# Attention passes: node work in chunks of two node tiles, its parts in fixed places of two steps, and one table tile in each step

## The chip, the cores and the metric

The kernel runs as one program on one core of one Trainium2 chip. The metric is the device time of one launch, in microseconds (us). The program before takes 4193.66 us (median of three runs, 4191.10 to 4195.27). Engines are named as in the profile: PE is TensorE's matmul, PEld its weight load, DVE is VectorE, ACT is ScalarE, POOL is GpSimd and SP is SyncE.

## The reference

A graph network over 3125 nodes with 128 features and 53125 edges, sorted by destination. Four blocks follow each other; the fourth, with three attention layers, is the one that matters here. Cut to it:

```python
for l in range(3):
    ht = jnp.einsum('nd,rdo->nro', h, W_rel[l])            # 16 relations
    h_rel = jax.ops.segment_sum(ht[src, etype], dst, num_segments=n)
    h_rel = h_rel + h @ W_loop[l] + b_rel[l]
    z = (h @ W_gat[l]).reshape(n, H, DH)                   # 4 heads of 32
    e = jax.nn.leaky_relu(el[src] + er[dst], 0.2)          # el, er: z times attn_l, attn_r, summed per head
    m = jax.ops.segment_max(e, dst, num_segments=n)
    ex = jnp.exp(e - m[dst])
    denom = jax.ops.segment_sum(ex, dst, num_segments=n)
    h_gat = jax.ops.segment_sum((ex / denom[dst])[:, :, None] * z[src], dst, num_segments=n)
    hc = jnp.concatenate([h_rel, h_gat.reshape(n, D) + b_gat[l]], axis=1) @ W_fuse + b_fuse
    if l == 0:
        hc = hc * jax.nn.sigmoid(jnp.concatenate([hc, avg], axis=1) @ W_gate + b_gate)
    h = jax.nn.relu(hc)
```

The output is the block's input plus the last h.

## The kernel before, in words

Three attention passes (0, 1 and 2), one for each layer, end the program; they begin at about 2320 us. Nodes lie in 25 tiles of 128. A pass has two kinds of work.

Edge work. 104 groups of 512 edges, four groups to a step, so 26 steps (0 to 25) in a pass. POOL gathers the rows of each source node (`indirect_dma_start`, L1554) into a ring of eight groups. In a step, DVE adds the two scores (L1903 to L1907; this document counts a step from the start of its L1907), PE turns them (L1650), DVE scans for the maxima (L1913, L1914), ACT takes the exponential (L1789), PE turns it back (L1661, L1663), DVE scales the rows (L1893) and builds the one-hot matrices of the next step (L1871), PE multiplies (`multiply`, L1619 to L1621) and DVE adds the sums to the accumulators (`add`, L1883 to L1888). PE multiplies for the groups 2 and 3 of the step before, then for 0 and 1 of its own; then it turns the next step's one-hot matrices (`turn_hot`, L1631), ACT copies them (L1776, L1772), and PE looks up the destinations' scores (`look_up`, L1642). The next step's L1903 on DVE waits for that.

Node work. As soon as the accumulators of some node tiles are complete, they go through a chain: *take* (DVE copies the denominators, L1982), *den* (PE spreads them over a head, L1725; DVE takes the maximum, the reciprocal and the products, L1986 to L1990), *fuse* (three matmuls on PE, L1730 to L1732, and one activation on ACT), in pass 0 also *gate* (matmul L1735, a sigmoid on ACT, L1845, two operations on DVE, L1994 and L1995), in pass 2 *out* (PE turns it, DVE adds x, SP stores). `CS` lists the chunks: five of four tiles, one of two and one of three. In passes 0 and 1 each finished node tile is then made into rows of the next pass's table (a *table tile*): four matmuls of 512 columns (`quarter`, L1704), four copies on ACT (L1813), the scores (L1709, L1818), a store of 2.1 MB that ACT issues (L1825), and a *split* of the scores on DVE (L1971 to L1975).

`attend_plan` lays the node work into the steps: one kind of the chain in a step (den, then fuse, then gate), and one table tile in a step as soon as one waits. On DVE the chain's part stands at the end of the step, in front of the next step's L1903; on PE it stands behind the multiply of group 3 of the step before. What has no place in the 26 steps is done behind them in `tail`. By the plan, pass 0 makes table tiles 0 to 15 in steps 9 to 24 and has nine in the tail; pass 1 makes 0 to 16 in steps 8 to 25 (step 24 has none) and has eight in the tail. Pass 2 makes none.

Every engine runs its own instructions in the order in which they are written, and waits on semaphores. `n_steps` is 26, `RING` 4.

Of the kernel before, what the change touches and what calls it, by code (L numbers as in the profile page):

```python
# [48 lines left out]
DEEP = 3  # L49
QUEUES = 16  # L50
# [1344 lines left out]
def attend_plan(l):  # L1395

    chain_of = ["den", "fuse"] + ["gate"] * (l == 0) + ["out"] * (l == LAYERS - 1)  # L1400
    with_tiles, n_steps = l < LAYERS - 1, NG // RING

    def tiles_of(q):
        return list(range(CS[q][0], CS[q][0] + CS[q][1])) if with_tiles else []

    kinds, takes, tiles, splits = ([[] for _ in range(n_steps + 1)] for _ in range(4))
    pending, waiting = [(kind, q) for q in range(len(CS)) for kind in chain_of], []
    for step in range(n_steps):
# [4 lines left out]
        if pending:  # L1413
            kind, q = pending[0]
            first = -(-(ready_after(CS[q]) - 1) // RING) + 1
            if kind != "den" or step >= first:
                pending.pop(0)
                if kind == "den":
                    takes[step - 1].append(("take", q))
                kinds[step].append((kind, q))  # L1420
                if kind == chain_of[-1]:
                    waiting += tiles_of(q)

    def drain(split, pending, waiting):
        order = list(split)
        while pending or waiting:
            if pending:
                kind, q = pending.pop(0)
                order += [("take", q)] * (kind == "den") + [(kind, q)]
                if kind == chain_of[-1]:  # L1430
                    waiting += tiles_of(q)
            if waiting:
                t = waiting.pop(0)
                order += [("tile", t), ("split", t)]
        return order

    tail = drain(splits[n_steps], pending, waiting)
    redo = drain([], [(kind, q) for q in range(len(CS)) for kind in chain_of], [])
    return kinds, takes, tiles, splits, tail, redo


def attend_layer(nc, n, l, table, er_table, table_next, er_next, flag_table, x_table, w_rel, ht, ht_next, out):
# [15 lines left out]
    kinds, takes, tiles, splits, tail, redo = attend_plan(l)  # L1458
    n_steps = NG // RING
    with Phase(nc, f"att{l}") as ph:  # L1460
# [55 lines left out]
        def now(table_of, i, p):  # L1516
            return table_of[2 * i + p] if 2 * i + p < n_steps else []
# [26 lines left out]
        with nc.Block() as block:  # L1544
# [13 lines left out]
            def _(sp):  # L1558
# [11 lines left out]
                def store(kind, q):  # L1570
# [4 lines left out]
                    elif kind == "out":  # L1575
                        i, c = times.next(kind), CS[q]
                        sp.wait_ge(x_new, i + 1)
                        full = min(c[1], N // P - c[0])
                        sp.dma_start(rows(out, (c[0], full)), o[:, 0:full, :]).then_inc(stored, 16)
# [10 lines left out]
                for part in both:  # L1590
                    with part.only(sp):
                        first, stop = part.first * 2, part.stop * 2
                        load(first)
                        for st in range(first, stop):
                            if st + 1 < stop:
                                load(st + 1)
                            for kind, q in now(splits, st // 2, st % 2) + now(kinds, st // 2, st % 2):
                                store(kind, q)
                        for kind, q in redo if part.extra else tail:
                            store(kind, q)  # L1600
                        if last:
                            sp.wait_ge(stored, 16 * (times.of["out"] + times.of["rest"]))
# [4 lines left out]
            def _(pe):  # L1607
# [37 lines left out]
                def step(i, p, first, final):  # L1645
                    new_tiles = now(tiles, i, p)
# [20 lines left out]
                    for kind, q in now(kinds, i, p):  # L1667
                        node(kind, q)
# [459 lines left out]
```

## Time and profile before

| | |
|---|---|
| median of three runs | 4193.66 us |
| the profiled execution's own time | 4194.75 us |
| its span, first to last instruction | 4192.4 us |
| PE busy | 2701.6 us (64%) |
| DVE busy | 2290.5 us (55%) |
| ACT busy | 866.1 us (21%) |
| POOL busy | 2783.8 us (66%) |
| mean granted PE clock | 0.814 |

The profile was taken in one execution of its own, 1.09 us over the median. Between the span and that execution's time lie 2.35 us outside the first and the last instruction. The busy shares are means over parts of the program with different limits; the change touches only the three attention passes, from 2320 us on. Time is therefore read step by step there: how long a step takes, and which engine comes last at its end.

### The profile page before, as it was taken

The page shows a single profiled execution, that of the slowest core. Times are in us where ns is not written, and L with a number is a line of the kernel's source. Part 1 is how long each engine was busy: PE and PEld are TensorE (multiplying, and loading weights), DVE is VectorE, ACT ScalarE, POOL GpSimd, SP SyncE. Part 2 cuts the span into 40 slices and gives each one's busy share as a digit, 9 for nine tenths or more (in the row PEclk, how much of TensorE's full clock was granted, in tenths as well). Part 3 has the DMA queues.
Part 4 walks back from the last instruction along what each step waited for, and adds up shares of the span by engine and source line. Part 5 has one row for each costly group of instructions (what it writes and reads, how often), then busy time and mean ns, then how long its engine had stood idle before and what let it go on. Part 6 is the DMA issues. An engine that isn't in the chain of part 4 may idle for free. (4 is left out here: it accounts for less than half of the span.)

```text
span 4192.4 us, 51351 instructions
## 1 busy us (share of the span) xinstructions
PE 2701.6 (64%) x15601; PEld 2089.4 (50%) x15601; DVE 2290.5 (55%) x5882; ACT 866.1 (21%) x1429; POOL 2783.8 (66%) x2930
## 2 busy tenths in 40 slices
PE   2565555656656666455665578887478877477776
PEld 2555543444434454333442566664366655366665
DVE  4233335444445545223334677874577776477776
ACT  1000010000000110111123234444224444322221
POOL 2777757777767777477773777771577773477773
PEclk8777777787778888667667789999789999778888
DMA  3222211222212222124435446664446664544442
GB/s 99 53 55 58 56 46 51 55 58 56 56 47 58 58 58 63 38 67 128 129 108 201 124 110 194 197 204 192 136 109 187 205 205 170 176 110 111 109 110 64
DMA packets 212183, 451.68 MB, mean 108 GB/s; under 512 B 110466, under 2 KB 130482, under 8 KB 202236
## 3 DMA queue, kind: packets, MB, share of 16 engines
q0 software_dynamic: 113152, 261.74, 24.3%
q10 hardware_dynamic: 14788, 106.26, 6.6%
q1 hardware_dynamic: 83926, 79.92, 5.8%
q8 instruction: 143, 2.34, 0.2%
q14 instruction: 174, 1.42, 0.1%
HBM read 277.80 MB, written 169.90 MB: 107 GB/s over the span
## 5 line engine op out<-in xcount | busy, mean ns | idle before, releaser
L1554 POOL DMA_INDIRECT att_g<-g_table,c_i x1248 | 1203.8, 965 | 690.8 <-issue 368.0
L663 POOL DMA_INDIRECT conv_g<-h_table,c_src x832 | 788.0, 947 | 299.7 <-issue 238.9
L696 PE MATMUL conv_sums<-conv_oh,conv_g 128*128 128x256 f32 x1664 | 569.0, 502 | 405.4 <-DMA conv_g<-h_table,c_src 378.0
L696 PEld LDWEIGHTS conv_sums<-conv_oh,conv_g 128*128 128x128 f32 x1664 | 396.1, 249 | 575.3 <-DMA conv_g<-h_table,c_src 479.4
L1619 PE MATMUL att_ps<-att_oh,att_g 128*128 128x128 f32 x2496 | 606.3, 328 | 63.0 <-DVE acc L1888 46.2
L1620 PE MATMUL att_ps<-att_oh,att_g 128*128 128x128 f32 x2496 | 529.2, 297 | 0.0
L663 POOL DMA_INDIRECT mean_g<-h_table,c_src x416 | 394.9, 949 | 173.8 <-issue 164.0
L1619 PEld LDWEIGHTS att_ps<-att_oh,att_g 128*128 128x128 f32 x2496 | 433.0, 214 | 145.0 <-issue 119.4
L663 POOL DMA_INDIRECT rel_g<-m_table,c_i x416 | 394.0, 947 | 162.8 <-issue 161.0
L1620 PEld LDWEIGHTS att_ps<-att_oh,att_g 128*128 128x128 f32 x2496 | 426.9, 214 | 0.0
L698 PE MATMUL mean_sums<-mean_oh,mean_g 128*128 128x128 f32 x832 | 222.1, 359 | 217.4 <-DMA mean_g<-h_table,c_src 206.9
L710 DVE TENSOR_TENSOR acc<-acc,conv_sums 128x256 f32 x208 | 87.7, 421 | 466.9 <-PE conv_sums L696 466.9
L698 PE MATMUL rel_sums<-rel_oh,rel_g 128*64 128x128 f32 x832 | 173.2, 380 | 219.8 <-DMA rel_g<-m_table,c_i 168.3
L698 PEld LDWEIGHTS mean_sums<-mean_oh,mean_g 128*128 128x128 f32 x832 | 171.4, 255 | 240.8 <-DMA mean_g<-h_table,c_src 230.0
L1621 PE MATMUL att_ps<-att_ohb,att_exd 128*128 128x128 bf16 x1248 | 289.9, 232 | 0.0
L683 DVE TENSOR_SCALAR conv_oh<-conv_iota,c_dstl,c_u 128x128 f32<-128x128 f32 x832 | 283.2, 405 | 0.5
L698 PEld LDWEIGHTS rel_sums<-rel_oh,rel_g 128*64 128x64 f32 x832 | 140.5, 196 | 256.9 <-DMA rel_g<-m_table,c_i 181.7
L710 DVE TENSOR_TENSOR acc<-acc,mean_sums 128x256 f32 x104 | 43.9, 422 | 346.6 <-PE mean_sums L700 346.4
L1893 DVE TENSOR_TENSOR att_g<-att_g,att_ps_w 128x512 f32<-128x512 f32 x312 | 214.3, 687 | 8.9 <-PE att_ps_w L1663 8.3
L1772 ACT COPY att_oht<-att_ps_turn 128x512 bf16<-128x512 bf16 x312 | 182.5, 585 | 161.2 <-PE att_ps_turn L1631 161.1
L700 PE MATMUL mean_sums<-mean_oh,ones 128*128 128x128 f32 x832 | 210.9, 346 | 0.0
L1776 ACT CAST att_ohb<-att_oh 128x512 bf16<-128x512 f32 x312 | 192.0, 621 | 77.4 <-DVE att_oh L1871 75.7
(319 smaller groups left out, 4230.3 us busy)
## 6 DMA issues: line engine op xcount, KB each, us to landing
g_table<-att_st ACTq DMA_DIRECT2D x24, 2080.0 KB
g_table<-x ACTq DMA_DIRECT2D x24, 2080.0 KB
g_table<-rel_st SPq DMA_DIRECT2D x12, 2080.0 KB
g_table<-acc SPq DMA_DIRECT2D x12, 2080.0 KB, 8.7
att_g<-g_table,c_i POOLq DMA_INDIRECT x1248, 2.8
conv_g<-h_table,c_src POOLq DMA_INDIRECT x832
mean_g<-h_table,c_src POOLq DMA_INDIRECT x416
rel_g<-m_table,c_i POOLq DMA_INDIRECT x416
```

What stands on the lines that cost most here:

```text
L663: pool.indirect_dma_start(self.g[:, b, j, :], None, self.table, bass.IndirectOffsetOnAxis(ap=self.idx[:, t:t + 1], axis=0)).then_inc(part. ...
L683: v.tensor_scalar(self.oh[:, k, j, 1, :], self.iota, self.n.c_dstl[:, t:t + 1], self.n.c_u[:, t:t + 1], ALU.is_equal, ALU.mult)
L696: ins = mm(self.ps[:, s, 0:2 * WIN], self.g[:, b, j, :], self.oh[:, k, j, :, :].rearrange("p a w -> p (a w)"), start=first, stop=last)
L698: ins = mm(self.ps[0:self.feats, s, 0:WIN], self.g[:, b, j, :], self.oh[:, k, j, 0, :], start=first, stop=last, skip_group_check=True)
L700: ins = mm(self.ps[:, s, WIN:2 * WIN], self.n.ones[:, :], self.oh[:, k, j, 0, :], start=False, stop=last, skip_group_check=True)
L1554: pool.indirect_dma_start(g[:, k, j, :], None, table, bass.IndirectOffsetOnAxis(ap=n.c_i16[:, t:t + 1], axis=0)).then_inc(part.got[k], 16)
L1619: nc.tensor.matmul(ps[:, s % SUMS, 0:WIN], g[:, k, j, 0:D], oh[:, k, j, :], start=j == 0, stop=j == TPG - 1, skip_group_check=True)
L1620: nc.tensor.matmul(ps[:, s % SUMS, WIN:2 * WIN], g[:, k, j, D:2 * D], oh[:, k, j, :], start=False, stop=j == TPG - 1, skip_group_check=True)
L1621: mm = nc.tensor.matmul(ps[:, s % SUMS, 2 * WIN:3 * WIN], exd[:, p, s, j, :, :].rearrange("p h d -> p (h d)"), ohb[:, k, j, :], start=Fals ...
L1772: nc.scalar.copy(oht[:, s, :, :], ps_t[:, :, :]).then_inc(hot_t, 1)
L1776: nc.scalar.copy(ohb[:, RING * p + s, :, :], oh[:, RING * p + s, :, :]).then_inc(half_hot, 1)
L1893: v.tensor_tensor(z, z, w, ALU.mult).then_inc(scaled, 1)
```

## The change

A chunk of the chain now has two node tiles (`PAIR`), the last three. A chain takes two steps. In the first, called A here, DVE does *take* at the step's start and *den* at its end (PE spreads the denominators early, behind the first quarter of the table tile). In the second, B, PE and ACT do *fuse* and, in pass 0, *gate* (in pass 2 *out*). What DVE still has to do (*late*) opens the step behind B. A chain begins in every second step, so that at most one table tile is made in each step. By the new plan, chains begin in steps 4, 6, 8, 10, 12, 14, 16, 18, 21, 23 and 25. Table tiles 0 to 15 are made in steps 6 to 21, 16 to 18 in steps 23 to 25, and six (19 to 24) are left for the tail, in both passes 0 and 1. The sigmoid and the exponential stand in different table sets, so each gate brings two `ACT_TABLE_LOAD`.

```diff
+PAIR = 2
 def attend_plan(l):
-    chain_of = ["den", "fuse"] + ["gate"] * (l == 0) + ["out"] * (l == LAYERS - 1)
+    closing = {0: ["gate", "late"], LAYERS - 1: ["out", "late"]}.get(l, [])
+    chains, tiles, splits = ([None] * (n_steps + 1) for _ in range(3))
+    for step in range(1, n_steps):
+        if step >= 2 and chains[step - 2] and with_tiles:
+            waiting += list(range(chains[step - 2][0], sum(chains[step - 2])))
         if waiting:
-            t = waiting.pop(0)
-            tiles[step].append(t)
-            splits[step + 1].append(("split", t))
+            tiles[step] = waiting.pop(0)
+            splits[step + 1] = tiles[step]
+        if t + PAIR <= NTABLE and not chains[step - 1] and RING * (step - 1) + 1 >= ready_after((t, PAIR)):
+            chains[step] = (t, PAIR)
...
@@ PE, step
                     for t in new_tiles:
                         quarter(t, 0)
+                    for c in begun:
+                        node("den", c)
                     if not first:
                         multiply(*before(i, p), 2)
...
                         multiply(*before(i, p), 3)
-                    for kind, q in now(kinds, i, p):
-                        node(kind, q)
+                    for c in chain:
+                        node("fuse", c)
                     for t in new_tiles:
                         quarter(t, 1)
                     multiply(i, p, 0)
                     for t in new_tiles:
                         quarter(t, 2)
+                    for c in chain:
+                        for kind in closing:
+                            node(kind, c)
...
@@ ACT, look_up
                             for t in new_tiles:
                                 keep_quarter(t, 2)
+                            for c in chain:
+                                node("gate", c)
...
@@ DVE, step
+                    for c in now(chains, i, p, 2):
+                        node("late", c)
+                    for c in now(chains, i, p):
+                        dve.wait_ge(added, i * 8 + (4 * p + 1))
+                        node("take", c)
...
                     add(i, p, 0)
-                    nodes = now(kinds, i, p) + now(splits, i, p) + now(takes, i, p)
-                    if any(kind in ("take", "den") for kind, q in nodes):
+                    for c in now(chains, i, p):
                         dve.wait_ge(added, i * 8 + (4 * p + 1 + RING))
-                    for kind, q in nodes:
-                        node(kind, q)
+                        node("den", c)
+                    for t in now(splits, i, p):
+                        node("split", t)
```

Line numbers of the changed kernel are some 20 to 30 higher: L1907 there is L1938, L1725 is L1747, L1704 is L1726, L1845 is L1871, L1986 is L2017.

DVE in pass 0, the end of a step that has a den and a table tile, up to the next step's scores. Before:

```order
L1888 TENSOR_TENSOR acc<-acc,att_ps 128x3x128
L1986 TENSOR_SCALAR att_d<-att_fb 128x512
L1988 RECIPROCAL att_d<-att_d 128x512
L1989 COPY att_rel_v<-acc 128x512
L1990 TENSOR_TENSOR att_rt<-acc,att_d 128x512
L1971 CAST att_er_parts<-att_er_new 128x4
```

The same place now, step A, and the start of the next A (behind B), where `late` and the take stand in front of the scores:

```order
L1914 TENSOR_TENSOR acc<-acc,att_ps 128x3x128
L2017 TENSOR_SCALAR att_d<-att_fb 128x256
L2019 RECIPROCAL att_d<-att_d 128x256
L2020 COPY att_rel_v<-acc 128x256
L2021 TENSOR_TENSOR att_rt<-acc,att_d 128x256
L2002 CAST att_er_parts<-att_er_new 128x4
```

```order
L2006 CAST att_er_parts<-att_er_rest 128x4
L2025 TENSOR_TENSOR att_d<-att_d,att_rt 128x256
L2026 TENSOR_SCALAR ht_second<-att_d 128x256
L2013 COPY att_d<-acc 128x256
L1934 TENSOR_REDUCE att_er<-att_ps_w 128x64
```

The den works on 256 columns in place of 512, and the gate's two products and the take have moved in front of a step's first instruction.

PE, where the denominators are spread (`att_fb<-att_d`). Before, behind the multiply of group 3; now, behind the turning of the scores and the first quarter of the table tile:

```order
L1621 MATMUL att_ps<-att_ohb,att_exd 128x128
L1725 MATMUL att_fb<-att_d,same_head 128x512
L1704 MATMUL att_fb<-att_wrel,ht_second 128x512
L1619 MATMUL att_ps<-att_oh,att_g 128x128
```

```order
L1666 MATMUL att_ps_x<-ident,att_x_v 16x128 x4
L1726 MATMUL att_fb<-att_wrel,ht_second 128x512
L1747 MATMUL att_fb<-att_d,same_head 128x256
L1635 MATMUL att_ps<-att_oh,att_g 128x128
```

The spread stands earlier in the step and is half as wide.

ACT in pass 0, in a step with a gate. Before:

```order
L1791 ACTIVATE att_fac<-att_diff 128x8
L1845 ACT_TABLE_LOAD
L1845 ACTIVATE att_d<-att_fb,att_gbias 128x512
L1813 COPY x<-att_fb 128x4x128
L1776 CAST att_ohb<-att_oh 128x512
L1813 COPY x<-att_fb 128x4x128
L1776 CAST att_ohb<-att_oh 128x512
L1772 COPY att_oht<-att_ps_turn 128x512
```

Now, step B:

```order
L1815 ACTIVATE att_fac<-att_diff 128x8
L1862 ACTIVATE att_rt<-att_fb,att_fbias 128x256
L1839 COPY x<-att_fb 128x4x128
L1798 CAST att_ohb<-att_oh 128x512
L1839 COPY x<-att_fb 128x4x128
L1871 ACT_TABLE_LOAD
L1871 ACTIVATE att_d<-att_fb,att_gbias 128x256
L1798 CAST att_ohb<-att_oh 128x512
L1794 COPY att_oht<-att_ps_turn 128x512
```

The fuse's activation and the gate's sigmoid now stand in one step, and the load of the sigmoid's table has moved in between the first two casts of the one-hot matrices.

## Rows read from the trace of the kernel before

**Rows 1.** Cores: span, and mean granted clock as a share of full speed.

```profile
core 0: 4192.4 us, clock 0.814
```

**Rows 2.** Stretches: from:to, length, busy us PE, PEld, DVE, ACT, POOL; clock, DMA, GB/s.

```profile
2323.80:2857.43 533.63, 411.99 (x3218) 328.23 (x3218) 410.18 (x1075) 215.10 (x362) 385.19 (x398) 0.93 0.56 164
2323.80:2445.86 122.06, 82.42 (x692) 71.86 (x692) 87.05 (x226) 32.57 (x60) 92.50 (x98) 0.85 0.42 111
2982.02:3514.44 532.42, 407.95 (x3210) 325.76 (x3210) 407.33 (x1072) 204.03 (x351) 383.57 (x398) 0.93 0.57 169
4146.96:4192.40 45.44, 26.54 (x155) 20.45 (x155) 23.49 (x55) 1.89 (x4) 0.00 (x0) 0.81 0.05 14
```

**Rows 3.** Stretches: steps 13 to 16 of pass 1.

```profile
3253.89:3274.13 20.24, 16.12 (x132) 12.64 (x132) 15.89 (x46) 9.46 (x17) 15.37 (x17) 1.00 0.72 218
3274.13:3297.03 22.90, 16.80 (x134) 12.99 (x134) 20.62 (x49) 11.13 (x18) 17.42 (x19) 1.00 0.65 203
3297.03:3319.50 22.47, 19.95 (x138) 14.67 (x138) 15.66 (x45) 8.69 (x16) 14.42 (x16) 0.92 0.62 189
3319.50:3340.78 21.28, 17.71 (x132) 13.63 (x132) 15.36 (x44) 9.46 (x17) 13.58 (x15) 0.92 0.63 194
```

**Rows 4.** Timeline, DVE: start us, us, engine, line, operation, tiles, [idle before <-releaser].

```profile
3273.48 0.36 DVE L1903 TENSOR_REDUCE att_er<-att_ps_w 128x64 f32<-128x192 f32 x1 [2.31 <-PE att_ps_w L1642]
...
3289.98 0.69 DVE L1986 TENSOR_SCALAR att_d<-att_fb 128x512 f32<-128x512 f32 x1
...
3294.56 0.69 DVE L1990 TENSOR_TENSOR att_rt<-acc,att_d 128x512 f32<-128x512 f32 x1
...
3296.37 0.36 DVE L1903 TENSOR_REDUCE att_er<-att_ps_w 128x64 f32<-128x192 f32 x1
```

**Rows 5.** Timeline, PE, steps 13 and 15 of pass 1.

```profile
3267.11 0.46 PE L1619 MATMUL att_ps<-att_oh,att_g 128*128 128x128 f32 x2 [0.44 <-DVE acc L1888]
...
3305.70 1.08 PE L1730 MATMUL att_fb<-ht_second,att_wfold 128*128 128x512 f32 x2
...
3308.33 1.02 PE L1704 MATMUL att_fb<-att_wrel,ht 128*128 128x512 f32 x2
```

**Rows 6.** Stretches: steps 6 (den) and 9 (take alone) of pass 2.

```profile
3749.37:3771.20 21.83, 15.62 (x124) 13.28 (x124) 19.78 (x43) 5.43 (x10) 16.64 (x18) 0.81 0.42 108
3811.73:3831.91 20.18, 14.13 (x122) 12.35 (x122) 15.40 (x40) 5.43 (x10) 15.31 (x16) 0.92 0.43 111
```

**Rows 7.** Timeline, DVE, a den over 256 columns, tail of pass 2.

```profile
4166.86 0.29 DVE L1982 COPY att_d<-acc 128x256 f32<-128x256 f32 x1
4168.02 0.42 DVE L1986 TENSOR_SCALAR att_d<-att_fb 128x256 f32<-128x256 f32 x1 [0.86 <-PE att_fb L1725]
...
4170.59 0.43 DVE L1990 TENSOR_TENSOR att_rt<-acc,att_d 128x256 f32<-128x256 f32 x1
```

**Rows 8.** Timeline, PE, a fuse over 256 columns, tail of pass 0.

```profile
2884.10 0.59 PE L1730 MATMUL att_fb<-ht,att_wfold 128*128 128x256 f32 x2
...
2884.97 0.59 PE L1732 MATMUL att_fb<-att_rt,wfuse 128*128 128x256 f32 x2
```

**Rows 9.** Timeline, PE, first quarter of the table tile in step 16 of pass 1.

```profile
3321.11 1.82 PE L1704 MATMUL att_fb<-att_wrel,ht 128*128 128x512 f32 x2 [0.73 <-ACT att_er_new L1821]
```

**Rows 10.** Timeline, ACT, the gate of step 12 of pass 0.

```profile
2584.97 1.28 ACT L1845 ACT_TABLE_LOAD   x1
2586.27 0.69 ACT L1845 ACTIVATE att_d<-att_fb,att_gbias 128x512 f32<-128x512 f32 x1
```

**Rows 11.** Timeline, ACT's DMA issues, tails of passes 0 and 1.

```profile
2946.72 0.33 ACTq L1825 DMA_DIRECT2D g_table<-att_st  x1
...
3543.85 0.33 ACTq L1825 DMA_DIRECT2D g_table<-x  x1
...
3558.68 0.33 ACTq L1825 DMA_DIRECT2D g_table<-x  x1
...
3591.01 0.93 ACTq L1825 DMA_DIRECT2D g_table<-att_st  x2
```

More of the change, by code:

```diff
@@ L1424, in drain @@
[L1424 to L1431, printed above, removed]
-            if waiting:
[L1433 to L1437, printed above, removed]
@@ L1438, in attend_plan, with whole, tiles_of @@
-    redo = drain([], [(kind, q) for q in range(len(CS)) for kind in chain_of], [])
-    return kinds, takes, tiles, splits, tail, redo
+    closing = {0: ["gate", "late"], LAYERS - 1: ["out", "late"]}.get(l, [])
+    chains, tiles, splits = ([None] * (n_steps + 1) for _ in range(3))
+    t, waiting, chunks = 0, [], []
+    def whole(c):
+        return [(kind, c) for kind in ["take", "den", "fuse"] + closing]
+    def tiles_of(c):
+        return [(kind, u) for u in range(c[0], c[0] + c[1]) for kind in ("tile", "split")] if with_tiles else []
@@ new lines, in attend_plan, with with_tile @@
+    done, begun = chains[n_steps - 2], chains[n_steps - 1]
+    tail = [("late", done)] if done and closing else []
+    if splits[n_steps] is not None:
+        tail.append(("split", splits[n_steps]))
+    splits[n_steps] = None
+    waiting = [("tile", u) for u in waiting] + (tiles_of(done)[::2] if done else [])
+    def with_tile(items):
+        for item in items:
+            tail.append(item)
+            if waiting:
+                tail.extend([waiting[0], ("split", waiting.pop(0)[1])])
@@ L1442, in attend_layer @@
+    if begun:
+        with_tile(whole(begun)[2:])
+        waiting += tiles_of(begun)[::2]
+    if t < NTABLE:
+        with_tile(whole(chunks[-1]))
+        waiting += tiles_of(chunks[-1])[::2]
+    while waiting:
+        tail.extend([waiting[0], ("split", waiting.pop(0)[1])])
+    redo = []
+    for c in CS:
+        redo += whole(c) + tiles_of(c)
+    splits[n_steps] = None
+    return chains, tiles, splits, tail, redo, chunks
 def attend_layer(nc, n, l, table, er_table, table_next, er_next, flag_table, x_table, w_rel, ht, ht_next, out):
@@ L1457, in attend_layer @@
     gating, last = l == 0, l == LAYERS - 1
-    kinds, takes, tiles, splits, tail, redo = attend_plan(l)
+    closing = ["gate"] * gating + ["out"] * last
+    chains, tiles, splits, tail, redo, chunks = attend_plan(l)
     n_steps = NG // RING
@@ L1645, in step @@
                 def step(i, p, first, final):
-                    new_tiles = now(tiles, i, p)
+                    new_tiles, begun, chain = now(tiles, i, p), now(chains, i, p), now(chains, i, p, 1)
                     pe.wait_ge(x_ready, i * 2 + (p + 2))
@@ L1711, in node @@
                 def node(kind, q):
-                    if kind in ("take", "split"):
+                    if kind in ("take", "split", "late"):
                         return
@@ L1791, in step @@
                     nc.scalar.activation(fac[:, p, :, :], diff[:, p, :, :], ACT.Exp).then_inc(fac_ready, 1)
-                    for kind, q in now(kinds, i, p):
-                        node(kind, q)
+                    for c in chain:
+                        node("fuse", c)
                     for t in new_tiles:
@@ L1798, in step @@
                             keep_quarter(t, 2)
+                        for c in chain:
+                            node("gate", c)
                     else:
-                        look_up(*after(i, p), new_tiles)
+                        look_up(*after(i, p), new_tiles, chain)
                     for t in new_tiles:
@@ L1976, in node @@
                         return
-                    if kind in ("tile", "fuse"):
+                    if kind not in ("take", "den", "late"):
                         return
-                    i, c = times.next(kind), CS[q]
+                    i, c = times.next(kind), q
                     w = c[1] * P
```

65 lines of the change are left out of this document (29 added, 36 removed).

## The prediction

> **What bounds the kernel now.** The span is 4192.4 us at a mean granted clock of 0.814 [rows 1]. Only the attention passes change, so the page's busy shares say little, and I cut the trace at the starts of L1907. The stretches by pass come first: the 25 steps up to the start of step 25 take 533.63 us in pass 0 and 532.42 us in pass 1; the first six steps, which hold no chain but one take, are 122.06 of them [rows 2]. Then the stretches by step, pass 1. Step 13 has a table tile and no den or fuse: 20.24 us. Step 14 has the same and a den over 512 columns: 22.90. Step 15 has a fuse: 22.47. Step 16 has neither, yet takes 21.28, and its granted clock is 0.92 against 1.00 [rows 3].
>
> What ends a step is the next L1903 on DVE. In step 13 it starts 19.59 us after the step did, and DVE sat idle 2.31 us before it, waiting for PE's look-up. In step 14 it has no idle time before it: DVE goes from the den (3289.98 to 3295.25, so 5.27 us) through the split straight into it [rows 4]. A den costs what does not fit into DVE's idle slot: DVE bounds that step. A fuse costs PE time. In step 13 PE waits 0.44 us for DVE's sums before the multiply of group 1; in step 15 the fuse takes 3305.70 to 3308.33, that is 2.63 us [rows 5]. 20.24 + 2.63 - 0.44 = 22.43, and 22.47 is measured. So a step is a loop through DVE, PE and ACT with a floor of about 20.2 us, 0.44 us of slack on PE and 2 to 3 us on DVE. POOL is no bound: it is busy 14 to 15 of 21 to 22 us in steps 15 and 16 [rows 3]. Pass 2 has no table tiles and so more slack on PE, but its den steps are also longer: 21.83 against 20.18 [rows 6].
>
> **Step A, den.** The den over 256 columns runs from 4168.02 to 4171.02, 3.00 us in place of 5.27 [rows 7]. Step 14 less 2.27 is 20.63; this holds while PE's look-up ends earlier, as it does in step 13 (19.59 + 0.65 = 20.24). PE's spread of the denominators moves ahead of the multiply of group 2. There PE next waits for ACT's exponential, so I cost it at nothing; without that cover it is a third of a fuse of 256 columns, 0.43 us. That fuse takes 2884.10 to 2884.97 and one more 0.43: 1.30 us [rows 8]. The take and, in pass 0, the gate's two products move to a step's start. DVE is idle there after a B, since the split of about 1.0 us is all that stands in that slot: nothing, and at worst their own 1 us.
>
> **Step B, fuse and gate.** In pass 1: 20.24 + 1.30 - 0.44 = 21.10. In pass 0 the gate's matmul adds 0.43 on PE, and ACT must do 1.28 us of table load and a sigmoid between two casts, in front of the copy that the second `turn_hot` waits for. The multiply of group 1 covers most of that. Laying ACT's queue out by its 0.6 us operations I get 0.45 us uncovered: 22.0. The bounds of this unknown are 0 and 1.75 us (nothing covered), over eight steps 0 and 14 us; I take the low side because ACT has idle time there.
>
> **The clock.** Step 16 shows what a low stretch costs: its first quarter takes 1.82 us for two matmuls [rows 9], where PE had been idle just before, and the step is 1.04 us longer than step 13 [rows 3]. PE is idle at every step's start, and longest behind a den, where DVE is late. This gets rarer behind a shorter den. I add 0.2 us to each A and each B: A 20.8, B 21.3 in pass 1 and 22.2 in pass 0.
>
> **The loops.** I keep the first six steps at 122.1: the chain that is now in steps 4 and 5 has no table tile beside it. Then come nine A and eight B with a table tile, step 20 with a table tile alone (20.5) and step 22 without one (20.3).
> Pass 0: 122.1 + 9 x 20.8 + 8 x 22.2 + 40.8 = 527.7, which is 5.9 less than 533.6.
> Pass 1: 122.1 + 187.2 + 8 x 21.3 + 40.8 = 520.5, 11.9 less than 532.4.
> Pass 2: five den steps lose 21.83 - 20.18 = 1.65 each; a den of 256 fits the slot: 8.3 less.
> Loops: 26.1 us less, although three table tiles more in pass 0 and two in pass 1 are made in them.
>
> **The tables.** Gates in the loop go from five to ten, with a sigmoid's and an exponential's table load each. The row shows 1.28 us for a load, and the sigmoid starts 0.02 us behind its end [rows 10]. The exponential's load comes before a wait for DVE and is covered. The Trainium skill, page "ScalarE: Activation LUTs", section "What ACT_TABLE_LOAD costs", adds a drain of about 1.38 us to each switch; by it the eight B steps of pass 0 would be some 11 us longer together. The row has no room for a drain behind the load, so I give the rule little weight.
>
> **The tails.** Behind the loop a table tile costs a cadence: from 3558.68 to 3591.01 five stores are issued, 6.47 us each [rows 11]. In pass 1 the first tile of the tail goes out 29.4 us after step 25 began (3543.85 - 3514.44) and the last at 76.6. Now six tiles in place of eight. The first at 29.4 again, the next two at 35.9 and 42.3. The last chunk's den on DVE (some 4 us for 384 columns, behind the split of the second tile) ends near 42, its fuse and relu near 45; I let the fourth tile follow at about 50.7, so 63.6 for the last: 13 less. If the chain were hidden it would be 61.7; if the split waits for the small store before it, 66. In pass 0 the last store goes at 2946.72, 89.3 after step 25 began. Now 29.4, then a gate with its load in front of the second tile (+2.5), and the last chunk's fuse and gate in front of the fourth: last store at 68 to 71, I take 69.5: 20 less. In pass 2, 45.44 us from step 25 to the end [rows 2], the take and den of chunk 20 leave the tail: 4166.86 to 4171.02 [rows 7], 4.2 us, of which I count 4. Tails: 37 us less.
>
> **Sum.** 26.1 + 37 = 63.1 off 4194.75, the profiled execution's own time (span 4192.4 [rows 1] and 2.35 around it), gives 4131.7; that execution was 1.1 over the median, so I say 4131 for the median.
>
> **Rivals.**
> 1. *Every step begins at the low clock.* PE idles at every step's start, which speaks for it; steps 13 and 14 at 1.00 speak against. Then A is 20.63 + 1.04 = 21.7, B 22.1 in pass 1 and 23.0 in pass 0: loops 542 and 535, so 8 and 3 us longer than before, pass 2 8 less, tails 37 less: 4159.
> 2. *The drain of the page decides.* 11 us on the forecast: 4142. The row of the gate speaks against it.
> 3. *Everything fits the slots.* All steps from 6 at 20.24: 122.1 + 19 x 20.24 = 506.7, 27 and 26 less, with 8 and 37: 4096. Against it: the sums for A and B reproduce two measured steps, and leave 0.4 and 0.9 us over.
> 4. *Slower: PE at the low clock through the table steps.* Passes 0 and 1 have 18 table steps each from step 6 on, and PE has 16.1 us of work at 1.00 in such a step [rows 3], with more of it now in B. Were the clock there down to the whole run's 0.814 [rows 1], PE would need 16.1 / 0.814 - 16.1 = 3.7 us more in each, hardly covered: 36 x 3.7 = 133 over the forecast, 4263. It turns slower than before where a table step gains more than 63 / 36 = 1.75 us, a clock below about 0.90. Against it: the loops with table tiles held 0.92 to 1.00, and gaps shrink.
> That the change does not do what it says is no rival: the order of the instructions has the halved den and 19 tiles in the loop.
>
> **Chances.** Forecast, 4131 with a range of its own of 4114 to 4148: 0.66. Rival 1 0.13, rival 2 0.05, rival 3 0.10, rival 4 0.04, and 0.02 for an end near 4194 by mishaps that offset it. The range 4104 to 4163 leaves out rival 4, that remainder and part of rival 3. About 0.2% (8 us) is what a measurement can tell from no change: faster 0.94, the same 0.02, slower 0.04.
>
> **What would show it.** Right: A steps at 20.6 to 21.0 with DVE's L1903 behind the split without idle time or nearly so, B steps at 21.1 to 21.5 in pass 1 and about 22 in pass 0, pass 2's steps all near 20.2, six stores in each tail. Last stores 63 to 64 us (pass 1) and 68 to 71 us (pass 0) after step 25 began. The slack on DVE is wrong if pass 2's A steps exceed 20.3. The table loads are mis-sized if B in pass 0 is over 1.5 us longer than in pass 1. The forecast as a whole is wrong if the granted clock in steps 6 to 24 falls under 0.90, or if POOL's gathers come last before L1903.

## The result, and the profile after

| | before | after |
|---|---|---|
| median | 4192.38 us (4186.31 to 4195.27) | 4155.98 us (4153.03 to 4158.17) |
| ratio, 95% interval | | 0.9913, 0.9897 to 0.9929 |
| forecast of the ratio (4131 of 4193.66) | | 0.985 |

The changed kernel is faster by 36.4 us; 63 were forecast. The direction held; the size did not. 4156 lies in the wider range of 4104 to 4163, but outside the forecast's own, 4114 to 4148. The mean clock is as before [rows 1]:

```profile
core 0: 4155.8 us, clock 0.815
```

First the three loops (steps 0 to 24), the first six steps of pass 0, and pass 2 from step 25 to its end, as in [rows 2]; the columns are the same.

```profile
2323.80:2862.82 539.02, 428.37 (x3290) 344.92 (x3290) 418.56 (x1122) 239.33 (x396) 384.81 (x398) 0.92 0.57 171
2323.80:2445.13 121.33, 88.35 (x702) 77.90 (x702) 90.16 (x233) 34.83 (x63) 92.06 (x96) 0.81 0.42 110
2970.62:3500.68 530.06, 415.86 (x3270) 336.74 (x3270) 412.78 (x1103) 211.01 (x367) 385.68 (x398) 0.93 0.58 174
3600.68:4112.94 512.26, 385.90 (x3110) 339.40 (x3110) 400.96 (x1027) 140.44 (x260) 386.73 (x398) 0.82 0.43 111
4112.94:4155.80 42.86, 24.81 (x151) 19.78 (x151) 22.62 (x53) 1.89 (x4) 0.00 (x0) 0.78 0.03 9
```

| us, profiled executions | before | after | difference | forecast |
|---|---|---|---|---|
| pass 0 loop | 533.6 | 539.0 | +5.4 | -5.9 |
| pass 1 loop | 532.4 | 530.1 | -2.4 | -11.9 |
| pass 2 loop | 520.3 | 512.3 | -8.0 | -8.3 |
| tails of passes 0, 1, 2 | 282.3 | 250.7 | -31.6 | -37 |
| sum | | | -36.6 | -63.1 |

A tail runs from the start of step 25 to the next pass's step 0, or to the end. The loops of passes 0 and 1 miss by 20.8 us, the tails by 5.4. By steps, pass 1, steps 9 (B), 10 (A), 12 (A), 13 (B) and 14 (A):

```profile
3155.60:3176.52 20.92, 17.24 (x138) 13.75 (x138) 15.74 (x45) 9.34 (x18) 16.05 (x17) 1.00 0.71 210
3176.52:3197.72 21.20, 16.62 (x134) 12.95 (x134) 18.88 (x48) 10.11 (x17) 16.32 (x17) 1.00 0.64 208
...
3218.98:3241.27 22.29, 18.13 (x134) 13.95 (x134) 18.51 (x48) 10.05 (x17) 15.39 (x17) 0.92 0.62 196
3241.27:3263.83 22.56, 18.87 (x138) 15.19 (x138) 15.71 (x45) 9.39 (x18) 17.11 (x18) 0.92 0.70 204
3263.83:3284.58 20.75, 16.56 (x134) 13.03 (x134) 18.57 (x49) 10.00 (x17) 13.52 (x16) 1.00 0.62 199
```

At a clock of 1.00 the steps of pass 1 are near what the sum said without its clock term: B 20.92 to 21.26 (21.10), A 20.63 to 21.20 (20.63). At 0.92, steps 12 and 13 are 1.1 to 1.6 us longer. DVE in the A steps 10 and 12; the den of step 10 is now 3.05 us long (3192.69 to 3195.74), as in [rows 7], and L1934 follows the split with no idle time [rows 4]:

```profile
3182.05 0.23 DVE L1909 TENSOR_SCALAR att_ps<-att_ps,att_fac 128x2 f32<-128x2 f32 x1 [0.42 <-PE att_ps L1637]
...
3192.69 0.42 DVE L2017 TENSOR_SCALAR att_d<-att_fb 128x256 f32<-128x256 f32 x1
...
3195.32 0.42 DVE L2021 TENSOR_TENSOR att_rt<-acc,att_d 128x256 f32<-128x256 f32 x1
...
3197.07 0.36 DVE L1934 TENSOR_REDUCE att_er<-att_ps_w 128x64 f32<-128x192 f32 x1
...
3225.97 0.23 DVE L1909 TENSOR_SCALAR att_ps<-att_ps,att_fac 128x2 f32<-128x2 f32 x1 [1.88 <-PE att_ps L1637]
```

In step 12 DVE waits 1.88 us in place of 0.42 for the sums of group 2, and nothing later in the step takes that up, because DVE has no slack left. PE in steps 10 and 12 shows where the 1.46 us come from:

```profile
3176.80 0.60 PE L1666 MATMUL att_ps_x<-ident,att_x_v 128*16 128x128 f32 x4 [0.83 <-DVE att_x_v L1938]
3178.14 1.10 PE L1726 MATMUL att_fb<-att_wrel,ht 128*128 128x512 f32 x2 [0.73 <-ACT att_er_new L1847]
3179.07 0.59 PE L1747 MATMUL att_fb<-att_d,same_head 128*128 128x256 f32 x2
...
3219.26 0.61 PE L1666 MATMUL att_ps_x<-ident,att_x_v 128*16 128x128 f32 x4 [0.83 <-DVE att_x_v L1938]
3220.60 2.05 PE L1726 MATMUL att_fb<-att_wrel,ht 128*128 128x512 f32 x2 [0.73 <-ACT att_er_new L1847]
3222.44 1.06 PE L1747 MATMUL att_fb<-att_d,same_head 128*128 128x256 f32 x2
```

The first quarter of the table tile takes 2.05 us in place of 1.10 (1.82 in [rows 9]) and the spread of the denominators 1.06 in place of 0.59. The granted clock there is 0.50, the lower of the two levels (1.2 of 2.4 GHz):

```profile
3220.60:3223.20 2.60, 2.60 (x4) 1.48 (x5) 2.53 (x4) 0.46 (x1) 2.13 (x2) 0.50 0.86 307
```

Step 10 has the same two gaps of 0.83 and 0.73 us on PE and no fall: what makes one fall and not the other is not to be read here. Steps 6 to 24 of pass 1 hold nine such stretches, of pass 0 ten; before, eight and nine. The number hardly changed. What changed is where in a step they begin, and what lies under them.

Before, eleven of the twelve stretches in steps 8 to 22 of the two passes begin 0.3 to 2.3 us into a step. In four fuse steps, each right behind a den, that costs nothing: 11, 15 and 19 of pass 0 and 15 of pass 1 take 22.44 to 22.48 us at 0.92, and the fuse steps without a stretch, 24 of pass 0 and 19 of pass 1, take 22.50 and 22.72 at 1.00. (The twelfth begins at the end of step 10 of pass 1, and step 11 takes 22.98.) PE has a wait of its own there, for ACT's exponential, 1.95 us in step 24; in step 19 the slow matmuls use it up but for 0.26. Steps 19 and 24 of pass 0, a piece of step 19, and PE at the end of that wait in each, before:

```profile
2726.10:2748.55 22.45, 19.92 (x138) 15.02 (x138) 15.65 (x44) 8.69 (x16) 14.95 (x17) 0.92 0.63 192
2834.93:2857.43 22.50, 18.27 (x138) 13.75 (x138) 15.35 (x45) 8.69 (x16) 10.34 (x11) 1.00 0.54 171
2727.50:2730.00 2.50, 2.50 (x12) 1.95 (x10) 2.40 (x3) 0.58 (x1) 1.19 (x2) 0.50 0.87 359
```

```profile
2731.91 0.38 PE L1661 MATMUL att_ps_x<-att_ends_v,selh 16*128 16x8 f32 x2 [0.26 <-ACT att_ex_v L1789]
2840.79 0.38 PE L1661 MATMUL att_ps_x<-att_ends_v,selh 16*128 16x8 f32 x2 [1.95 <-ACT att_ex_v L1789]
```

Now the four stretches in B steps of pass 1 (13, 15, 17 and 19) begin 6.6 to 7.6 us into the step, behind PE's wait for the exponential, and these steps take 22.56 to 22.99 us for 20.92. In the A steps 12, 16 and 18 they begin 1.5 to 1.7 us in, as before, but PE's wait for the exponential is 0.24 us there (step 10), and the steps take 21.93 to 22.32. In pass 0 the steps 15, 17 and 19 (B) have one 19.3 to 19.6 us in, and take 23.26 for 22.13. A piece of step 13 of pass 1, now:

```profile
3248.00:3250.50 2.50, 2.50 (x14) 2.32 (x13) 2.36 (x8) 0.00 (x0) 1.89 (x3) 0.50 0.98 316
```

A B step of pass 1: the fuse takes 1.35 us (3164.00 to 3165.35, forecast 1.30), and behind it the multiply of group 1 no longer waits as in [rows 5].

```profile
3164.00 0.65 PE L1752 MATMUL att_fb<-ht_second,att_wfold 128*128 128x256 f32 x2
...
3165.35 1.02 PE L1726 MATMUL att_fb<-att_wrel,ht 128*128 128x512 f32 x2
```

Pass 0, step 7, the gate on ACT [rows 10] and what PE then waits for:

```profile
2480.50 1.28 ACT L1871 ACT_TABLE_LOAD   x1
2481.80 0.47 ACT L1871 ACTIVATE att_d<-att_fb,att_gbias 128x256 f32<-128x256 f32 x1
```

```profile
2483.36 0.38 PE L1647 MATMUL att_ps_turn<-identb,att_ohb 128*128 128x128 bf16 x4 [0.63 <-ACT att_ohb L1798]
```

That step takes 22.13 us at 1.00. Pass 2, step 6 (A), against [rows 6]; then DVE there, and PE at the step's start, where the clock is 0.50:

```profile
3723.59:3744.44 20.85, 15.42 (x124) 13.41 (x124) 17.61 (x44) 5.43 (x10) 15.96 (x17) 0.83 0.45 117
```

```profile
3729.64 0.23 DVE L1909 TENSOR_SCALAR att_ps<-att_ps,att_fac 128x2 f32<-128x2 f32 x1 [0.94 <-PE att_ps L1637]
```

```profile
3723.91 1.02 PE L1666 MATMUL att_ps_x<-ident,att_x_v 128*16 128x128 f32 x4 [1.20 <-DVE att_x_v L1938]
3724.73 1.06 PE L1747 MATMUL att_fb<-att_d,same_head 128*128 128x256 f32 x2
```

The B steps there take 20.1 to 20.2 us but for step 15, as the sum had it, but eight of the nine A steps from 6 on (all but 16) have 20.6 to 20.9. That the loop came out so near its forecast all the same is luck: the five steps that had a den before (6, 10, 14, 18 and 23) lost 4.8 us together, not 8.3, and steps 15 and 16, which have no place in the sum, lost 4.9. These two, before and now:

```profile
3936.53:3982.02 45.49, 38.71 (x254) 33.21 (x254) 30.04 (x80) 11.35 (x21) 29.36 (x32) 0.69 0.40 101
3908.48:3949.11 40.63, 30.56 (x254) 27.09 (x254) 33.28 (x84) 11.32 (x21) 30.64 (x33) 0.88 0.44 114
```

The tails, ACT's stores against [rows 11], pass 0 (step 25 begins at 2862.82) and pass 1 (3500.68):

```profile
2892.36 0.33 ACTq L1851 DMA_DIRECT2D g_table<-x  x1
2903.72 0.33 ACTq L1851 DMA_DIRECT2D g_table<-att_st  x1
...
2935.10 0.94 ACTq L1851 DMA_DIRECT2D g_table<-att_st  x2
...
3565.22 0.93 ACTq L1851 DMA_DIRECT2D g_table<-att_st  x2
```

Last stores 72.3 us after step 25 (forecast 68 to 71) and 64.5 (63 to 64).

### The profile page after: what moved, and what is told of

It reads as the page before. It is cut to its first block and busy times, and to the rows that moved or that the text cites. A ratio compares the mean times of both kernels' runs of the same rounds, so it can differ in the third digit from the quotient of the medians.

```text
span 4155.8 us, 51818 instructions
## 1 busy us (share of the span) xinstructions
PE 2691.4 (65%) x15731; PEld 2101.0 (51%) x15731; DVE 2303.3 (55%) x5972; ACT 884.6 (21%) x1461; POOL 2787.2 (67%) x2930
## 3 DMA queue, kind: packets, MB, share of 16 engines
q14 instruction: 175, 1.43, 0.1%
```

## The experiments

The theory, C: the sums of the steps are right, and the missing time is low-clock stretches that now fall where a step has no slack for them. The rivals: TensorE's early spread of the denominators (E), the table loads in pass 0 (T), the smaller chunks themselves (H). All ratios are against runs of the kernel before on the same chip. The times of passes come from one profiled execution each.

**e1_fill.** Matmuls whose result nobody reads keep PE busy in its gaps.

```diff
+                def fill(count):
+                    for _ in range(count):
+                        nc.tensor.transpose(spare, n.identb[:, :], n.identb[:, :])
...
                     t.then_inc(x_turned, 1)
+                    if new_tiles:
+                        fill(8)
...
                         multiply(*before(i, p), 2)
+                    fill(10)
...
                     for t in new_tiles:
                         scores_of(t)
+                    fill(8)
```

> The changed kernel, with idle PE time filled: 8 bf16 turns of the identity behind the turning of the scores (where a table tile follows), 10 behind the multiply of group 2, 8 at the end of a step, all into an unused part of a PSUM bank; nothing else. Theory C (the missing 25 us are low-clock stretches that now fall where PE ends the step, and PE idle time brings them on): the low stretches in steps 6 to 24 of passes 0 and 1 (10 and 9 in the changed kernel) fall to 3 or fewer each, B steps of pass 1 that took 22.6 to 23.0 go to about 21.0, the loops of passes 0 and 1 lose 10 to 15 us each, time 4125 to 4140. Rival D (the clock falls for another reason, or PE's own work in B is what costs): as many low stretches, time 4150 to 4170, longer by what the filling does not hide.

4140.33 us, ratio 0.9869 (0.9849 to 0.9890): 16 us faster by the medians, with more work. The loops of passes 0 and 1, then steps 12 and 13 of pass 1:

```profile
2322.40:2853.88 531.48, 444.41 (x3884) 368.54 (x3884) 417.98 (x1123) 238.47 (x396) 385.12 (x398) 0.95 0.57 173
2962.35:3480.71 518.36, 433.43 (x3864) 361.45 (x3864) 411.87 (x1103) 210.06 (x367) 386.69 (x398) 0.96 0.59 178
...
3210.92:3231.69 20.77, 17.94 (x160) 14.62 (x160) 18.46 (x48) 9.97 (x17) 15.51 (x17) 1.00 0.66 213
3231.69:3252.61 20.92, 18.50 (x164) 15.30 (x164) 15.79 (x46) 9.22 (x18) 16.05 (x17) 1.00 0.68 209
```

No stretch begins in steps 6 to 24 of pass 1, and its loop loses 11.7 us: 518.4, where the forecast had 520.5. Nine stretches had cost 1.3 us each on average. Pass 0 keeps three of ten, and its loop loses 7.5 us, less than the 10 to 15 expected; the time is just past the 4125 to 4140 of theory C.

**e2_den_late.** PE's spread of the denominators goes back behind the multiply of group 3.

```diff
-                    for c in begun:
-                        node("den", c)
                     if not first:
                         multiply(*before(i, p), 2)
...
                         multiply(*before(i, p), 3)
+                    for c in begun:
+                        node("den", c)
```

> The changed kernel, with PE's spread of the denominators in step A moved back behind the multiply of group 3, where it stood before; nothing else. Theory E (the early spread delays the multiply of group 2, for which DVE waits with its add): A steps of pass 2 go from 20.84 to 20.2, DVE's wait of about 0.9 us before that add goes, 6 to 7 us less in pass 2 and as much or more in each of passes 0 and 1 together: time 4136 to 4148. Rival (the A steps are longer by DVE's own den, which the slot does not hide): no change, 4152 to 4160.

4157.42 us, 0.9897 (0.9876 to 0.9918): no faster than the change. In step 8 of pass 2, an A step, DVE no longer waits at its add, and the A steps of that pass take 20.1 to 20.6 us; but the loop of pass 0 is 542.6.

```profile
3772.46 0.23 DVE L1909 TENSOR_SCALAR att_ps<-att_ps,att_fac 128x2 f32<-128x2 f32 x1
```

**e3_exp_gate.** The sigmoid as 1 / (1 + exp(-x)): no table load, two operations more on DVE.

```diff
-ACT.Sigmoid, bias=gbias[:, 0:1])
+ACT.Exp, bias=gbias[:, 0:1], scale=-1.0)      # gbias negated
...
                         dve.wait_ge(sig, i + 1)
+                        link(v.tensor_scalar(d[:, 0:w], d[:, 0:w], 1.0, None, ALU.add))
+                        link(v.reciprocal(d[:, 0:w], d[:, 0:w]))
```

> The changed kernel, with the gate's sigmoid as 1 / (1 + exp(-x)): ACT uses the exponential's table, so no table is loaded for a gate, and DVE adds one and takes a reciprocal of 256 columns in late. Theory F (the load between the casts delays the one-hot copies and thereby the look-up): B steps of pass 0 that took 22.13 at the full clock go to 21.4 to 21.6, as the sum of the prediction has it without ACT's part of 0.45, and pass 0's loop loses 4 to 8 us: time 4148 to 4152. Rival G (the load is hidden, pass 0's B steps are longer than pass 1's by PE's gate matmul and the clock): same, 4153 to 4160, or longer by DVE's 2.2 us in late if that slot has no room.

4162.27 us, 0.9922 (0.9904 to 0.9940): not faster. Undisturbed B steps of pass 0 fall from 22.13 to 21.3, so the load was worth 0.8 us in each, but others stay at 21.8 to 23.0 and the tail of pass 0 grows from 107.8 to 112.1. Pass 1 has the same instructions here as in the changed kernel, yet five stretches in steps 6 to 24 in place of nine, and its loop takes 524.6 us in place of 530.1: the number differs between executions, and four fewer are worth 1.4 us each, with no filling.

**e4_chunks3.** `PAIR = 3`.

> The changed kernel with chunks of three node tiles in place of two (PAIR 3), so a chain begins in every third step, 18 table tiles in the loop and seven in the tail. Theory H (a den costs what its length exceeds DVE's slot): with 384 columns the den is about 4.1 us, so A steps at 21.7, B steps at 21.7 (fuse of 384 columns 1.95 us), the third step 20.3; three steps 63.7 against 1.5 times (20.7 + 21.0) = 62.6 at the full clock, about 6 us more in each loop of passes 0 and 1, and one more tile in each tail, 6.5 each: time 4170 to 4185. Rival (fewer dens and gates pay more than their length costs, above all in pass 0): loops no longer, 4150 to 4165.

4185.31 us, 0.9973 (0.9957 to 0.9988). The loops are 542.6, 535.6 and 512.5 and the tails of passes 0 and 1 116.6 and 109.7: two tiles are the better chunk. The direction is that of theory H, the sizes are off: A steps take 22.0 to 22.4 us at 0.98 to 1.00 for the 21.7 expected, and each of these tails is 9 to 10 us longer for 6.5.

**e5_before_fill.** The control: the three fillings of e1_fill in the kernel before.

> The kernel before with the same filling matmuls on TensorE at the same three places of a step (8 behind the turned scores when a table tile follows, 10 behind the multiply of group 2, 8 at a step's end). A control: the same filling made the changed kernel 4155.98 -> 4140.33. Theory C (the changed kernel lost time because low-clock stretches now fall where TensorE ends the step): before has as many stretches (9 and 8 in steps 6 to 24 of passes 0 and 1), but some lie in steps that VectorE's den bounds, so filling is worth less there: 3 to 9 us, 4185 to 4191. Rival G (low-clock stretches cost the same in both, so they are no part of the missing gain): filling is worth 15 us or more here too, 4179 or less.

4196.96 us, 1.0002 (0.9992 to 1.0011): nothing, which is outside both expectations. The loops of passes 0 and 1:

```profile
2326.44:2860.62 534.18, 437.01 (x3796) 355.97 (x3796) 411.89 (x1074) 215.28 (x362) 384.26 (x398) 0.94 0.56 164
2983.06:3517.40 534.34, 441.25 (x3788) 361.05 (x3788) 408.19 (x1072) 204.28 (x351) 382.53 (x398) 0.93 0.57 168
```

It is a weaker control than meant: in pass 1 seven stretches of eight remained, so that pass tells nothing. In pass 0 nine became four, and the loop is 534.2 against 533.6. By steps that zero is a sum of gains and losses. Step 15, a fuse step, lost its stretch and takes 22.54 us for 22.48, which supports C. Steps 21 and 22 lost theirs and take 20.24 each for 21.28 and 21.25: there a stretch had cost 1.0 us before too. Against that, the fuse steps 11 and 19, with a stretch in both kernels, take 23.2 for 22.45, and step 9 takes 21.6 for 20.4. So a stretch was not free everywhere in the kernel before, and the filling has a price of its own beside a stretch.

**e6_fill_late.** e1_fill and e2_den_late together.

> The changed kernel with the filling of e1_fill, and TensorE's spread of the denominators behind the multiply of group 3. Alone the later spread took VectorE's wait away (pass 2's A steps 20.84 -> 20.2 to 20.5) but not the time, which I put down to low-clock stretches that fell elsewhere. If that is right, with the filling the spread's 0.4 to 0.6 us in each A step shows in the total: some 20 A steps outside the low stretches, 6 to 12 us under e1_fill: 4128 to 4134. If the early spread is covered in passes 0 and 1 after all (rival): 4138 to 4142.

4142.43 us, 0.9882 (0.9865 to 0.9900): the first expectation failed. Pass 2 gains (507.1), but in pass 0 nine stretches are back (538.2). I read it as the early spread having been filling itself, which was not tried alone.

**e7_fill_turn.** e6_fill_late, and PE's two waits between the turnings of the one-hot matrices filled.

```diff
                         for s in range(1, RING):
                             turn_hot(*after(i, p), s)
+                            if s < RING - 1:
+                                for _ in range(4):
+                                    nc.tensor.transpose(spare_x, n.identb[:, :], n.identb[:, :])
```

> As e6_fill_late, with four more filling matmuls behind the second and the third turning of the one-hot matrices, where TensorE waits 0.6 to 0.7 us for ScalarE's copy. Theory C: the B steps of pass 0 that take 22.5 to 23.0 have a low stretch that begins behind these gaps; with them filled all come to 22.1, 3 to 6 us under e6_fill_late. Rival: ScalarE's longer chain in these steps (table load) is what makes them long; then nothing, within 2 us of e6_fill_late.

4135.73 us, 0.9865 (0.9849 to 0.9882). The three loops:

```profile
2324.30:2856.89 532.59, 453.71 (x4084) 378.58 (x4084) 420.88 (x1122) 238.87 (x396) 383.86 (x398) 0.95 0.59 173
2963.74:3481.91 518.17, 440.01 (x4064) 369.17 (x4064) 413.62 (x1102) 210.20 (x367) 384.07 (x398) 0.98 0.60 178
3580.71:4088.21 507.50, 394.80 (x3760) 350.86 (x3760) 403.28 (x1027) 140.34 (x260) 380.65 (x398) 0.91 0.43 113
```

They are 1.0, 14.3 and 12.8 us under before, 28 in all, where the forecast had 5.9, 11.9 and 8.3, 26.1 in all: the sum agrees better than its terms. Of the seven B steps 7 to 19 of pass 0 four are at 22.1 to 22.2. Steps 15 and 17 still have a stretch and take 22.9 and 23.3; step 13 takes 22.48 at 1.00, so its 0.35 us more are not the clock's. The gaps account for part of them only.

**e8_all.** e7_fill_turn with the gate of e3_exp_gate.

> As e7_fill_turn, with the gate's sigmoid made of an exponential, an add and a reciprocal, so that ScalarE loads no table for it. Alone it took 0.8 us from an undisturbed B step of pass 0 (22.13 -> 21.3) but nothing from the total. With the clock held: 8 B steps by 0.8 = 6 us under e7_fill_turn, less the 4 us by which pass 0's tail grew in e3_exp_gate: 2 us under it, 4120 to 4130. If the table load was what set off the low stretches of pass 0, e8 and e7 differ by 6 us or more.

4143.89 us, 0.9879 (0.9862 to 0.9895): not faster than e7 (by the medians slower, the intervals overlap). Pass 0's loop is 523.8, 8.8 shorter, and its B steps 7 to 19 are 21.4 to 21.6; the tail is 113.0 in place of 106.8, and pass 1, which has no gate, came out 8.2 longer over loop and tail. Of this last, 2.7 us lie in steps 22 and 23, where this execution has two stretches and that of e7 none; nothing here explains the rest.

**e9_best.** The exponential only in the ten gates inside the loop.

```diff
+                        if i < LOOPED:
+                            nc.scalar.activation(d[...], fb[...], ACT.Exp, bias=gneg[:, 0:1], scale=-1.0).then_inc(sig, 1)
+                        else:
+                            nc.scalar.activation(d[...], fb[...], ACT.Sigmoid, bias=gbias[:, 0:1]).then_inc(sig, 1)
```

> e7_fill_turn (fillings, late spread), with the gate's sigmoid made of an exponential in the ten gates inside the loop and left as it is in the two of the tail. In e8_all the exponential everywhere took pass 0's loop from 532.6 to 523.8 and put its tail from 106.8 to 113.0. If the load is the cost in the loop and the longer chain of DVE (an add and a reciprocal more) the cost in the tail, this keeps the first and drops the second: 4135.7 - 8.8 = 4127, between 4123 and 4131, loop 524, tail 107. Rival: e8's short loop in pass 0 was a lucky pattern of the clock, not the load: 4133 to 4140.

4132.21 us, 0.9845 (0.9828 to 0.9861), the fastest of all by its median, though its interval overlaps that of e7; it lies between the two expectations. The loop of pass 0, and a B step of it:

```profile
2327.44:2853.93 526.49, 453.35 (x4084) 379.74 (x4084) 443.29 (x1142) 213.78 (x377) 381.49 (x398) 0.95 0.59 175
...
2471.89:2493.26 21.37, 19.57 (x174) 16.16 (x174) 18.78 (x49) 10.21 (x19) 16.18 (x18) 1.00 0.70 211
```

Pass 0's tail is 106.5, and no B step from 7 to 19 takes over 21.6. So the table load was the cost in the loop and DVE's longer chain the cost in the tail.

**e10_fill_turn.** e7_fill_turn with the spread of the denominators in its early place.

> e7_fill_turn with TensorE's spread of the denominators back in its early place. If the early spread costs what pass 2 of the changed kernel shows (0.6 us per A step): 27 A steps, some hidden: 5 to 12 us over e7, 4141 to 4148. If the later spread only shifts the same wait in passes 0 and 1 (e6_fill_late was no faster than e1_fill): within 3 us of e7, 4133 to 4139.

4140.74 us, 0.9868 (0.9852 to 0.9885), between the two expectations. The loops are 534.2, 519.2 and 506.7, within 1.7 us of e7; the tails of passes 0 and 1 are 5.5 longer together, though the edit touches only their first step, 25. So the runs do not show that the early spread cost these 5 us. Pass 2, step 6, an A step with the early spread:

```profile
3709.22:3729.18 19.96, 14.71 (x150) 13.10 (x150) 17.56 (x44) 5.43 (x10) 15.31 (x16) 0.97 0.45 119
```

```profile
3714.25 0.21 DVE L1922 TENSOR_SCALAR att_ps<-att_ps,att_fac 128x2 f32<-128x2 f32 x1
```

With the clock at 0.97 DVE does not wait at its add at all, and all nine A steps of pass 2 from step 6 on take 19.9 to 20.3 us; in the changed kernel eight of them took 20.6 to 20.9. Theory E is down to the clock too: in pass 2 the early spread cost time where PE ran it at the low level.

**e11_tiles_in_tail.** Table tiles 16 to 18 wait for the tail.

```diff
-        if waiting:
+        if waiting and step < 22:
             tiles[step] = waiting.pop(0)
```

> The changed kernel, with table tiles 16 to 18 (steps 23 to 25) made behind the loop in passes 0 and 1, so nine tiles in each tail as before in pass 0. The price of a tile behind the loop by my forecast is one cadence of 6.47 us, and in a loop step 0.3 to 0.8 us. Tails 19.4 us longer each, 38.8 together, loops 3 us shorter: 4156 + 36 = 4192, that is the time before; then the measured gain of the change is all in these places of the table tiles. Rival: the tail waits for its last chunk's chain, and tiles fill it: 10 to 20 us longer in all, 4166 to 4176.

4190.56 us, 0.9984 (0.9975 to 0.9994). The tails of passes 0 and 1:

```profile
2861.57:2984.88 123.31, 69.16 (x279) 38.92 (x279) 43.06 (x116) 51.06 (x71) 17.06 (x18) 0.80 0.48 174
3517.16:3637.50 120.34, 66.26 (x275) 37.75 (x275) 40.55 (x110) 47.45 (x67) 17.09 (x19) 0.81 0.49 184
```

15.5 and 20.3 us longer, 35.8 together (38.8 expected): a tile in the tail costs 6.0 us. The loops of passes 0 and 1 did not get 3 us shorter for it, they are 0.8 and 2.2 us longer. Without these places the change gives back nearly all of its gain.

**e12_fill_edges.** e1_fill without the ten fillings behind the multiply of group 2.

> e1_fill without the ten fillings behind the multiply of group 2, so that TensorE's gap before it turns the exponentials (0.7 to 1.3 us) is open again while those at the boundary of two steps stay filled. If the gap at the boundary alone sets off the low-clock stretches: as e1_fill, 4138 to 4143, pass 1 with at most one. If every gap counts: between, 4145 to 4152, with 3 to 7 stretches in pass 1's steps 6 to 24.

4153.47 us, 0.9893 (0.9876 to 0.9909). It splits by pass: pass 1 keeps its gain (521.0, two stretches in steps 6 to 24), passes 0 and 2 lose theirs (539.2 and 511.4). That reads as if the boundary's gaps matter most in pass 1 and all of them elsewhere, but it is one execution, and e3_exp_gate shows that the number of stretches moves by itself; neither expectation holds as written.

## Why the prediction was right and wrong

The time lies where rival 1 (4159) had it, which is why the wider range held and the forecast's own did not. The sums of the steps and the tails were right in kind; the clock's term was not.

**Step A, den: right.** At full clock 20.63 to 21.20 us for 20.63 in pass 1; DVE bounds it.

**Step B in pass 1: right.** 20.92 to 21.26 for 21.10. The step that the sum was compared with, step 15 before, had a clock of 0.92 [rows 3]: it held a stretch that cost nothing there, and the same sum could not show what a stretch costs in a B.

**Step B in pass 0: nearly right, for one term too small.** 22.13 for 22.0. The table load was put at 0.45 us uncovered; e3_exp_gate and e9_best put it at 0.8 (22.13 less 21.3 to 21.4). The drain of rival 2 is not there: the sigmoid starts 0.02 us behind the load in the changed kernel too.

**The early spread, costed at nothing: right at full clock, wrong at the low one.** 0.65 us in an A step of pass 2 at 0.83, none at 0.97 (e10_fill_turn). The prediction's sign for too little slack on DVE, an A step of pass 2 over 20.3, was met; but the wait is for PE's late sums, and it is gone in e2_den_late and e10_fill_turn with the same den on DVE.

**The clock: the step that failed.** The prediction had 0.2 us for each A and B, 3.4 us in each of the two loops; the stretches cost 11.7 in pass 1 (530.1 less 518.4 in e1_fill, nine stretches, 1.3 us each). It read the cost of one from step 16 (1.04 us), which was near, and then argued that they would get rarer because the gap behind a den shrinks. The gap did shrink, from 3.24 us (step 15 of pass 1 before) to 1.43 (step 13 now), but the stretches did not get rarer: ten and nine in place of nine and eight. And it missed where they fall. Behind the long den, the stretch at a step's start ended in PE's wait for the exponential, and was free. Now it begins behind that wait in the B steps, where PE's chain ends the step, and in the A steps DVE, which ends them, waits for PE's late sums (1.88 us for 0.42 in step 12). Not every stretch was free before: in a step without den or fuse it cost 1.0.

The two loops miss by 11.3 and 9.6 us, of 26.5 in all, and of pass 0's part some 3 are the table loads (eight times 0.35, an estimate). That leaves 18 us for the clock, two thirds of the miss. The Trainium skill, page "TensorE: Matmul & The Clock Gate", section "What's actually happening", has it that the low clock is the default and that activity releases it. e1_fill agrees: with more matmuls the clock of pass 1's loop rose from 0.93 to 0.96, and the kernel became 16 us faster. The same section puts the penalty of the ramp to full clock below 1% of a typical kernel's span. Here these 18 us are 0.4% of the span, so the sizes agree, but they are half of what the change gained.

**Rival 1** (every step begins at the low clock, 4159) came nearest the number, but not by its mechanism: steps 6 to 24 of the two passes, 38 in all, hold 19 stretches, and only 7 of these begin in the first 2 us of a step. The dearer ones, 1.6 to 2.1 us in the B steps of pass 1, made up for the rest. Its test, loops of 542 and 535, was met in part (539 and 530). Rivals 3 and 4 were wrong: the undisturbed A and B steps are 0.4 to 1.9 us over 20.24, and the clock of the loops was 0.92 and 0.93.

**The tails: right in kind, 5.4 us too good.** Pass 1 gave 12.3 for 13. Pass 0 gave 16.8 for 20: the first gate of the tail moves a tile back by 4.9 us (2903.72 - 2892.36 = 11.36, less 6.47), where 2.5 was allowed. Pass 2 gave 2.6 for 4. The price of a tile there is confirmed by e11_tiles_in_tail (6.0 us for 6.47): the 31.6 us of the tails are most of what the change gives.

**What stays open.** What decides which gap brings a fall, and why the falls now come later in a B step; why the B steps 15 and 17 of pass 0 keep theirs in e7_fill_turn; and the 4 us by which pass 1's tail differs between executions of the same instructions there (98.8 in e7_fill_turn, 103.1 in e9_best).

## What to carry to other kernels

When a change takes slack out of a loop, price again what that slack hid, slow stretches of TensorE first: behind the long den one cost nothing, elsewhere 1.0 us before, and 1.3 us on average after. TensorE's gaps of 0.4 to 1.4 us in a loop of 20 us can be worth filling with spare matmuls where the steps have no slack for a slow stretch (0.9913 to 0.9869 here, nothing in the kernel before). Work moved from a serial tail into a loop's slack can pay its whole price, here 6 us a tile.

## What was not expected of the hardware

The granted clock falls to its lower level in steps in which PE is busy 18 to 19 of 22.5 us and never idle for longer than 1.43 us at a time (12 and 13 of pass 1). Two steps with equal gaps (10 and 12 of pass 1) can go different ways, so a count of gaps does not give a count of falls. The same instructions had nine stretches in one execution and five in another (pass 1, e3_exp_gate). And spare matmuls are a small burden at full clock: e7_fill_turn adds some 800 to a loop of passes 0 and 1, and no step of pass 1 at full clock got longer by more than 0.5 us. Beside a stretch they can cost more: 0.8 us in the fuse steps 11 and 19 of pass 0 in e5_before_fill.
